# Attention and FFN layer on eight cores: probabilities turned by DMA transposes instead of by TensorE

## The chip, the cores and the metric

One Trainium2 chip, eight cores, the same program on each. The time is the device time in microseconds of the slowest core. Every core computes 512 of the 4096 tokens; no data goes from core to core.

## What is computed

```python
xn = _layernorm(x, axis=-1)
s = _L0_attn_ref(xn, Wqkv, bqkv, Wo, bo)                     # 16 heads of 32, causal, ALiBi
g = _silu(_L0_ffn_ref(xn, gate_up_packed, gate_up_scales, down_packed, down_scales))
x = x + s * g
...
scores = jnp.einsum('bhid,bhjd->bhij', q, k) * scale
scores = scores + alibi_causal_bias(s, NUM_HEADS)
attn = jax.nn.softmax(scores, axis=-1)
out = jnp.einsum('bhij,bhjd->bhid', attn, v)
```

x is 4 x 1024 x 512, float32. The FFN weights come as 4-bit codes with a scale per group of 128; it is `silu(gate) * up`, times the down weights, over its root mean square.

## The kernel before

**Number format.** Every matmul on values that must keep float32's exactness works on halves: a number is scaled and written as a float16 high part (ScalarE) and a float16 low part, the rest (VectorE or POOL). Products of two such operands take three matmuls per block (high-high, high-low, low-high; `products`, L650).

**Tiling.** A core has four query tiles of 128 rows. A *step* is one head and one query tile, 64 steps in all. Step n of a head handles the tile with `WIDTH` 256, 1024, 512 or 768 key columns, in this order (causal, so a tile needs only part of the keys). In step s:

- `scores(s)` (L731): TensorE multiplies q and k, which hold both halves on 128 partitions, into one of two PSUM slots. It runs two steps ahead.
- `masked_max(s)` (L1057): VectorE adds the distance bias, writes the negated scores to `scores_sb` (one place for each of the four tiles) and the row minimum to `mn`.
- `exponent(s)` (L865): ScalarE takes the exponential in place, with the row sums.
- `transposes(s)` (L744): TensorE turns each 128x128 block of float32 probabilities, up to four blocks a *unit*, into one of two PSUM banks `pt` (L647 in `fill_transposes`). The same two banks serve the units of the decoded weights (`turn_weights`, L665) and of the output (`turn_output`, L765). A unit waits until the unit two before it is read (`unit_free`).
- `unit_to_hi` (L839, L844) and `unit_to_lo` (L1002, L1010): ScalarE writes the high half of the unit to `pt_sb`, VectorE the low half. `pt_sb` holds four units.
- `times_values(s)` (L749): TensorE multiplies each turned block, high and low, as the stationary operand with the 64 columns of v halves of that head (L760). It runs two steps behind the scores' step, so `times_values(s - 2)` in step s.
- `head_out(h)` (L1068 on VectorE, L554 on POOL): once a head is done, its output is summed, scaled by the reciprocal of the row sums and biased.

**What fills TensorE.** Between these stand pieces of four matmuls or three (L655, `piece`): q and k of later head groups, the gate and up products of the 11 FFN tiles, and from step 48 the down product y. `fill_plan` (L65) spreads all 504 of them evenly over `steps + TAIL_WEIGHTS`, here 64 + 2 = 66 steps (`LAST`), with the q and k pieces at fixed steps. What ends in a step is read out by ScalarE and VectorE in the next one (`ENDED`). The decoding of the weights is tied to step numbers (`bits_at`, `diag_at`, `dec_at`).

**Queues.** Each engine runs a fixed list; the order is written out by hand. SP issues all DMAs. In its loop over heads (L471) it loads q and k of head h in eight DMAs (L490, L497) as soon as `slot_full` shows that head h - 2 has its scores. Ahead of head 14 it loads the output weights `wo_in` (1 MB, L481), which ScalarE splits one quarter a step from step `WO_AT` = 53 (`SPLIT_AT`, L837, VectorE L999). When the splits are done it loads the residual `xres` (1 MB, L503). POOL uses `xres` in `output_base` (L584), in steps `LAST - 3` and `LAST - 2` for the first two tiles, before its `head_out(15)`. After the loop TensorE projects with `wo_sb` (`project`, L769) and turns the last four heads (`turn_output(KT - 1)`, L825); VectorE and POOL multiply with the gates and add.

Of the kernel before, what the change touches and what calls it, by code (L numbers as in the profile page):

```python
# [17 lines left out]
ALU = mybir.AluOpType  # L18
# [7 lines left out]
P = 128  # L26
# [77 lines left out]
TAIL_WEIGHTS = [1.0, 1.0]  # L104
# [3 lines left out]
def gated_attention_ffn(nc, x, wqkv, colb_t, bv, wo, bo, gu_packed, gu_scales, dn_packed, dn_scales,  # L108
# [18 lines left out]
    UNITS_OF = [-(-w // 512) for w in WIDTH]  # L127
    H_UNITS = sum(UNITS_OF)
    OUT_STEP = {58: 0, 60: 1, 62: 2}

    def prob_base(s):

        return s // QT * H_UNITS + sum(UNITS_OF[:s % QT])

    def prob_units(s):
        return UNITS_OF[s % QT] if 0 <= s < STEPS else 0

# [67 lines left out]
    for s in range(LAST):  # L205
        if 1 <= s <= STEPS:
            for n in range(UNITS_OF[(s - 1) % QT]):
                unit["p", s - 1, n] = len(unit)
# [11 lines left out]

    def units_of(s):

        w = WIDTH[s % QT]
        return [(unit["p", s, n], (prob_base(s) + n) % 4, 4 * n, min(512, w - 512 * n) // P)
                for n in range(UNITS_OF[s % QT])]

    with ExitStack() as ctx:
# [29 lines left out]
        staged = x_region[:, 2048:3072].rearrange("p (c n) -> p c n", c=2)  # L257
        diag = [x_region[:, n * 1024:(n + 1) * 1024].bitcast(F16) for n in range(2)]
        gates = x_region[:, 0:QT * D].rearrange("p (t d) -> p t d", t=QT)
        wo_in = x_region[:, QT * D:QT * D + KT * D].rearrange("p (k d) -> p k d", k=KT)  # L260
        xres = x_region[:, QT * D:2 * QT * D].rearrange("p (t d) -> p t d", t=QT)
        xo = sb("xo", [P, QT, D], F32)
        scores_sb = sb("scores_sb", [P, sum(WIDTH)], F32)
        scores_of = [scores_sb[:, sum(WIDTH[:k]):sum(WIDTH[:k + 1])] for k in range(QT)]
# [3 lines left out]
        pt_sb = sb("pt_sb", [P, 4, 2, 512], F16)  # L268
        dist = sb("dist", [P, S], F32)
        tf = sb("tf", [P, 2, 512], F32)  # L270
        th = sb("th", [P, 2, 512], F32)
# [80 lines left out]
        unit_used = sem("unit_used")  # L352
# [86 lines left out]
        def _(sp):  # L439
# [31 lines left out]
            for h in range(HEADS):  # L471
# [28 lines left out]
            sp.wait_ge(split_hi, SPLITS)  # L500
            sp.wait_ge(split_lo, SPLITS)
# [8 lines left out]
        def _(pool):  # L510
# [103 lines left out]
            for s in range(LAST + 1):  # L614
# [6 lines left out]
                if s > QT and s % QT == 1 and s // QT <= HEADS:  # L621
                    head_out(s // QT - 1)
# [13 lines left out]
        def _(pe):  # L636
# [107 lines left out]
            def transposes(s):  # L744
# [518 lines left out]
```

## Time and profile before

| | us |
|---|---|
| Median of 3 runs (265.56 to 265.99) | 265.73 |
| The profiled execution | 266.23 |
| its span, slowest core (the eight: 262.6 to 264.4) | 264.4 |

The busy time of an engine is the time in which at least one of its instructions ran; TensorE's is modelled from pipelined matmuls. A row by line names the line, the engine, the operation and the tiles, then count, busy time and the mean of one, and the idle time ahead of it with what ended it. The granted TensorE clock is 1.00 in the whole loop and between 0.984 and 0.994 as a mean over the span of each core.

### The profile page before, as it was taken

How to read it: one execution, taken by the hardware profiler on the slowest of the kernel's cores; microseconds unless marked ns; L12 is line 12 of the kernel's file. 1: busy time of each engine (PE TensorE's matmuls, PEld its weight loads, DVE VectorE, ACT ScalarE, POOL GpSimd, SP SyncE). 2: the span in 40 equal slices, each digit the busy share in tenths (PEclk: the TensorE clock that was granted, in tenths of full speed). 3: DMA queues.
4: the chain of work that ended last, by engine and by line, in shares of the span. 5: the costliest groups of instructions: out<-in, count | busy, mean ns of one | idle time of the engine just before them, and what ended most of it. 6: DMA issues, size and time to landing. Idle time of an engine off the chain costs nothing.

```text
span 264.4 us, 5538 instructions; the slowest of 8 cores (262.6 to 264.4 us)
## 1 busy us (share of the span) xinstructions
PE 243.0 (92%) x1931; PEld 143.7 (54%) x1931; DVE 199.4 (75%) x429; ACT 180.7 (68%) x378; POOL 127.8 (48%) x157
## 2 busy tenths in 40 slices
PE   5298989999897979999999998999999999999994
PEld 2134534456564646666666664655666655666541
DVE  4377986677898898877788879797788668777335
ACT  2414357668978778976887986968787679678320
POOL 1012987825668258553162965647131331305783
PEclk9869999999999999999999999999999999999999
DMA  6998501220202020232011120202024210220004
GB/s 161 285 277 171 148 0 48 73 51 11 62 0 60 4 59 5 61 97 60 12 50 32 30 65 0 60 2 60 2 60 171 53 37 24 60 103 0 4 0 159
DMA packets 14763, 17.28 MB, mean 65 GB/s; under 512 B 3088, under 2 KB 9360, under 8 KB 14608
## 3 DMA queue, kind: packets, MB, share of 16 engines
q1 hardware_dynamic: 14736, 16.93, 23.7%
q8 instruction: 16, 0.26, 0.4%
q14 instruction: 11, 0.09, 0.1%
HBM read 9.58 MB, written 1.05 MB: 40 GB/s over the span
## 4 chain that ended last, share of the span: by engine, by line
PE 62%; DVE 14%; ACT 10%; issue 5%; DMA 4%; SPq 2%; POOL 1%; ACTq 0%; DVEq 0%; POOLq 0%
PE work L655 33%; PE pt L647 11%; PE ops L760 5%; DVE pt_sb L1010 4%; DMA h_region<-in_wqkv 3%; PE longs L740 3%; PE pt L676 2%; ACT scores_sb L870 2%; ACT pt_sb L844 2%; PE longs L774 2%; PE work L693 2%; PE shorts L740 1%; DVE xT L1008 1%; DVE scores_sb L1064 1%; PE work L774 1%
## 5 line engine op out<-in xcount | busy, mean ns | idle before, releaser
L1010 DVE SCALAR_TENSOR_TENSOR pt_sb<-pt,pt_sb 128x512 f16<-128x512 f32 (+1 forms) x96 | 54.8, 597 | 27.5 <-ACT pt_sb L844 27.0
L655 PE MATMUL work<-xT,wgu_sb 128*128 128x512 f16 x264 | 64.5, 379 | 0.3 <-POOL wgu_sb L533 0.3
L870 ACT ACTIVATE scores_sb<-scores_sb,mn 128x256 f32<-128x256 f32 (+1 forms) x64 | 52.7, 824 | 2.4 <-DVE mn L1064 2.4
L844 ACT ACTIVATE pt_sb<-pt 128x512 f16<-128x512 f32 (+1 forms) x96 | 46.4, 516 | 10.8 <-PE pt L647 10.6
L647 PE MATMUL pt<-ident,scores_sb 128*128 128x128 f32 x320 | 46.1, 274 | 1.1 <-DVE pt_sb L1010 0.7
L647 PEld LDWEIGHTS pt<-ident,scores_sb 128*128 128x128 f32 x320 | 37.1, 141 | 13.3 <-issue 5.4
L655 PE MATMUL work<-xT,wqkv_sb 128*128 128x512 f16 x144 | 35.1, 379 | 0.8 <-issue 0.6
L655 PEld LDWEIGHTS work<-xT,wgu_sb 128*128 128x128 f16 x264 | 23.6, 98 | 21.7 <-issue 0.8
L548 POOL TENSOR_TENSOR x_region<-ident,scales_in 128x512 f16<-128x512 f16 (+2 forms) x36 | 35.1, 989 | 0.1
L1064 DVE CUSTOM_DVE_ANT_0 scores_sb<-longs,dist 128x1024 f32<-128x1024 f32 (+1 forms) x32 | 34.3, 1073 | 0.0
L574 POOL TENSOR_TENSOR h_region<-th,h_region 128x512 f16<-128x512 f32 x11 | 12.7, 1158 | 40.4 <-ACT h_region L918 40.4
L655 PE MATMUL work<-wqkv_sb,h_region 128*128 128x512 f16 x132 | 31.4, 379 | 0.0
L760 PEld LDWEIGHTS ops<-vals,pt_sb 128*128 128x128 f16 x640 | 27.4, 98 | 4.5
L760 PE MATMUL ops<-vals,pt_sb 128*128 128x64 f16 x640 | 29.1, 193 | 0.0
L525 POOL TENSOR_TENSOR qk_nat<-tf,qk_nat 128x512 f16<-128x512 f32 x12 | 14.5, 1208 | 19.6 <-ACT qk_nat L863 19.6
L655 PE MATMUL work<-wqkv_sb,xT 128*128 128x512 f16 x84 | 19.2, 379 | 1.1 <-DVE xT L1008 1.1
L655 PEld LDWEIGHTS work<-xT,wqkv_sb 128*128 128x128 f16 x144 | 13.0, 98 | 13.3 <-issue 0.8
L676 PE MATMUL pt<-x_region,code_bits 128*128 128x128 f16 x132 | 13.1, 219 | 6.4 <-DVE wgu_sb L1010 4.3
L533 POOL TENSOR_TENSOR wgu_sb<-x_region,wgu_sb 128x512 f16<-128x512 f32 (+1 forms) x14 | 15.5, 1104 | 6.3 <-ACT wgu_sb L886 6.3
L655 PEld LDWEIGHTS work<-wqkv_sb,h_region 128*128 128x128 f16 x132 | 12.0, 98 | 11.6
L1064 DVE CUSTOM_DVE_ANT_0 scores_sb<-shorts,dist 128x256 f32<-128x256 f32 (+1 forms) x32 | 17.5, 546 | 0.1
L740 PE MATMUL longs<-k,q 128*128 128x512 f16 x64 | 17.4, 353 | 0.0
(87 smaller groups left out, 346.8 us busy)
## 6 DMA issues: line engine op xcount, KB each, us to landing
k<-qk_nat SPq DMA_DIRECT2D x64, 64.0 KB, 2.0
h_region<-in_wqkv SPq DMA_DIRECT2D x12, 256.0 KB, 8.7
q<-qk_nat SPq DMA_DIRECT2D x64, 32.0 KB, 1.9
x_region<-in_x SPq DMA_DIRECT2D x3, 512.0 KB, 10.0
x_region<-in_wo SPq DMA_DIRECT2D x1, 1024.0 KB, 6.7
x_region<-in_x SPq DMA_DIRECT2D x1, 1024.0 KB, 7.0
out<-x_region SPq DMA_DIRECT2D x4, 256.0 KB, 2.1
code_region<-in_gu_packed SPq DMA_DIRECT2D x1, 704.0 KB, 8.7
```

The costliest lines, as they stand in the source:

```text
L525: nc.gpsimd.tensor_tensor(qk_nat[:, buf, 1, cols], tf[:, i % 2, :], qk_nat[:, buf, 0, cols], ALU.subtract).then_inc(qk_lo, 1)
L533: nc.gpsimd.tensor_tensor(lo, staged[:, n % 2, 0:dec_width(d)], hi, ALU.subtract).then_inc(dec_lo, 1)
L548: nc.gpsimd.tensor_tensor(diag[k % 2][:, q * n * P:(q + 1) * n * P].rearrange("p (b e) -> p b e", b=n), ident16[:, :].unsqueeze(1).broadca ...
L647: mm = nc.tensor.transpose(pt[u % 2][:, i * P:(i + 1) * P], source(i), ident[:, :])
L655: mm = nc.tensor.matmul(dst, *terms[i], start=(i == 0), stop=(i == n - 1))
L676: mm = nc.tensor.matmul(pt[u % 2][:, b * P:(b + 1) * P], codes_of, diag[k % 2][:, block * P:(block + 1) * P], start=True, stop=True)
L740: mm = nc.tensor.matmul(slots[s % 2][:, c:e], q4[:, h % 2, i * P:(i + 1) * P], k4[:, h % 2, c:e], start=True, stop=True)
L760: mm = nc.tensor.matmul(dst, pt_sb[:, place, c, b * P:(b + 1) * P], vals[:, t, h * 2 * DH:(h + 1) * 2 * DH], start=(t == 0 and c == 0), st ...
L844: nc.scalar.activation(dst, src, ACT.Copy, scale=scale).then_inc(unit_hi, 1)
L870: nc.scalar.activation(scores_of[n], scores_of[n], ACT.Exp, bias=mn[:, s % 4:s % 4 + 1], scale=-1.0, accum_out=sums[:, h % 2, TILE[n]:TILE ...
L1010: nc.vector.scalar_tensor_tensor(out=dst, in0=src, scalar=scale, in1=hi, op0=ALU.mult, op1=ALU.subtract).then_inc(unit_lo, 1)
L1064: nc.vector.tensor_tensor_reduce(scores_of[n], slots[s % 2][:, 0:WIDTH[n]], dist[:, S - WIDTH[n]:S], -SLOPES[s // QT] / QK_SCALE ** 2, 3e3 ...
```

## The change

The row sums, maxima and exponentials stay. The probabilities are no longer turned by TensorE and halved afterwards. ScalarE writes the high half (Copy, float16) of the whole step from `scores_sb` to `p_nat`, VectorE the low half beside it, both untransposed. One DMA transpose a step, issued by SP, turns the 2 x `WIDTH` columns of 128 rows into `p_turned`. The value products take the blocks from there and run four steps behind the scores' step instead of two (`LAG`), so there are 68 steps. `scores_sb` has two places instead of four. SP's list is now: q and k of heads 0 and 1, then for each step the transpose, and behind the transpose of each head's first step the loads of the head two later. The output weights are loaded ahead of head 15 and the residual after the last transpose; both have other places in SBUF (the rings of the gate and up weights), and so has `th`.

```diff
-TAIL_WEIGHTS = [1.0, 1.0]
+LAG = 4
+TAIL_WEIGHTS = [1.0] * LAG
...
+        rings = wgu_sb[:, :, :, :, :].rearrange("p r c k n -> p r (c k n)").bitcast(F32)
+        wo_in = rings[:, 0, :].rearrange("p (k d) -> p k d", k=KT)
+        xres = rings[:, 1, :].rearrange("p (t d) -> p t d", t=QT)
...
# sync
-            for h in range(HEADS):
+            def load_head(h):
...
-                if h == HEADS - 2:
-
-                    sp.wait_ge(unit_full, unit["dec", DECS - 1] + 1)
-                    sp.wait_ge(dec_lo, len(staged_no))
+                if h == HEADS - 1:
+
+                    sp.wait_ge(work_full, number["up", 7] + 1)
                     sp.dma_start(wo_in, wo).then_inc(wo_loaded, 16)
...
-            sp.wait_ge(split_hi, SPLITS)
-            sp.wait_ge(split_lo, SPLITS)
+            def turn_probabilities(s):
+
+                n = s % QT
+                sp.wait_ge(p_lo, s + 1)
+                if s >= QT:
+                    sp.wait_ge(p_used, s - QT + 1)
+                sp.dma_start_transpose(p_blocks[n], p_halves[n]).then_inc(p_in[n], 16)
+
+            load_head(0)
+            load_head(1)
+            for s in range(STEPS):
+                turn_probabilities(s)
+                if s % QT == 0 and s // QT + 2 < HEADS:
+                    load_head(s // QT + 2)
+
+            sp.wait_ge(work_full, number["up", 9] + 1)
             x_own = x.rearrange("(n two p) d -> two p n d", two=2, p=P)[0]
             sp.dma_start(xres, x_own).then_inc(xres_in, 16)
...
# tensor: times_values
-                for u, place, b0, blocks in units_of(s):
-                    pe.wait_ge(unit_lo, split_no[u] + 1)
...
+                pe.wait_ge(p_in[n], 16 * (h + 1))
+                blocks = WIDTH[n] // P
+                for t in range(blocks):
+                    for c in range(2):
+                        mm = nc.tensor.matmul(dst, p_blocks[n][:, c * blocks + t, :],
...
# tensor: the loop
-                if 1 <= s <= STEPS:
-                    transposes(s - 1)
-
-                late = (s - 2) % QT == 0
-                if 2 <= s < STEPS + 2 and not late:
-                    times_values(s - 2)
+
+                late = (s - LAG) % QT == 0
+                if LAG <= s < STEPS + LAG and not late:
+                    times_values(s - LAG)
...
# scalar: exponent
+                act.wait_ge(exp_done, s + 1)
+                if s >= QT:
+                    act.wait_ge(p_in[n], 16 * h)
+                nc.scalar.activation(p_halves[n][:, 0:WIDTH[n]], scores_of[n], ACT.Copy,
+                                     scale=P_SCALE).then_inc(p_hi, 1)
...
# vector
-                if s >= QT:
-                    dve.wait_ge(unit_full, units_of(s - QT)[-1][0] + 1)
+                if s >= 2:
+                    dve.wait_ge(p_lo, s - 1)
...
+            def prob_to_lo(s):
+                n, w = s % QT, WIDTH[s % QT]
+                dve.wait_ge(p_hi, s + 1)
+                nc.vector.scalar_tensor_tensor(out=p_halves[n][:, w:2 * w], in0=scores_of[n], scalar=P_SCALE,
+                                               in1=p_halves[n][:, 0:w], op0=ALU.mult,
+                                               op1=ALU.subtract).then_inc(p_lo, 1)
...
             for s in range(LAST + 1):
+                if 1 <= s <= STEPS:
+                    prob_to_lo(s - 1)
                 if s + 1 < STEPS:
                     masked_max(s + 1)
-                if 1 <= s <= STEPS:
-                    for u, place, b0, blocks in units_of(s - 1):
...
-                if s > QT and s % QT == 1 and s // QT <= HEADS:
-                    head_out(s // QT - 1)
+                if s >= LAG + QT - 1 and (s - LAG) % QT == QT - 1:
+                    head_out((s - LAG) // QT)
```

## Rows read from the trace of the kernel before

**Rows 1.** The page, part 1: busy time, share of the span and instructions of each engine.
```profile
PE 243.0 (92%) x1931; PEld 143.7 (54%) x1931; DVE 199.4 (75%) x429; ACT 180.7 (68%) x378; POOL 127.8 (48%) x157
```

**Rows 2.** Busy time by stretch: loop to step 47, loop from step 48, tail.
```profile
core 1: us, PE busy (x) PEld busy (x) DVE busy (x) ACT busy (x) POOL busy (x), PEclk, DMA share, GB/s
50.20:201.70 151.50, 144.33 (x1275) 89.65 (x1274) 125.12 (x275) 121.78 (x260) 79.81 (x98) 1.00 0.16 45
201.70:249.70 48.00, 47.79 (x418) 30.13 (x417) 34.29 (x80) 33.64 (x74) 15.88 (x27) 1.00 0.15 41
249.70:264.40 14.70, 10.80 (x53) 4.98 (x50) 5.99 (x9) 2.58 (x5) 8.36 (x8) 0.96 0.20 73
```

**Rows 3.** The same view, windows of 20 us of the loop's first stretch.
```profile
60.00:80.00 20.00, 18.92 (x173) 11.29 (x169) 16.81 (x37) 17.47 (x38) 12.75 (x14) 1.00 0.09 23
80.00:100.00 20.00, 16.72 (x146) 10.48 (x146) 18.27 (x37) 16.27 (x34) 11.43 (x15) 1.00 0.15 39
100.00:120.00 20.00, 19.55 (x182) 12.23 (x179) 16.30 (x40) 16.90 (x37) 11.56 (x15) 1.00 0.20 56
120.00:140.00 20.00, 20.00 (x185) 13.03 (x184) 15.69 (x34) 15.77 (x34) 7.75 (x11) 1.00 0.14 37
140.00:160.00 20.00, 20.00 (x184) 12.69 (x182) 16.12 (x42) 17.30 (x39) 13.11 (x17) 1.00 0.16 42
160.00:180.00 20.00, 18.27 (x167) 11.16 (x166) 17.86 (x37) 14.63 (x32) 10.31 (x13) 1.00 0.09 22
180.00:200.00 20.00, 19.67 (x173) 12.19 (x171) 15.39 (x35) 16.27 (x37) 8.78 (x13) 1.00 0.21 57
```

**Rows 4.** Waits of the engines: us in total, times, longest.
```profile
DVE pt_sb L1010 <- ACT pt_sb L844: 27.0, 43, 1.6
```

**Rows 5.** Timeline of TensorE around eight transposes: start, duration, instructions.
```profile
204.63 1.04 PE L647 MATMUL pt<-ident,scores_sb 128*128 128x128 f32 x8
205.50 0.81 PE L655 MATMUL work<-wqkv_sb,h_region 128*128 128x512 f16 x3
```

**Rows 6.** Groups by line, shapes apart: halving instructions and the widest exponential.
```profile
L1010 DVE SCALAR_TENSOR_TENSOR pt_sb<-pt,pt_sb 128x512 f16<-128x512 f32 x64 | 42.7, 687 | 22.5 <-ACT pt_sb L844 22.3
L844 ACT ACTIVATE pt_sb<-pt 128x512 f16<-128x512 f32 x64 | 36.0, 586 | 9.1 <-PE pt L647 9.0
L870 ACT ACTIVATE scores_sb<-scores_sb,mn 128x1024 f32<-128x1024 f32 x16 | 18.3, 1144 | 1.1 <-DVE mn L1064 1.1
L1010 DVE SCALAR_TENSOR_TENSOR pt_sb<-pt,pt_sb 128x256 f16<-128x256 f32 x32 | 13.3, 417 | 5.1 <-ACT pt_sb L844 4.7
L844 ACT ACTIVATE pt_sb<-pt 128x256 f16<-128x256 f32 x32 | 12.0, 375 | 1.7 <-PE pt L647 1.6
L999 DVE SCALAR_TENSOR_TENSOR wo_sb<-x_region,wo_sb 128x512 f16<-128x512 f32 x4 | 2.7, 675 | 0.0
L837 ACT ACTIVATE wo_sb<-x_region 128x512 f16<-128x512 f32 x4 | 2.5, 629 | 0.0
```

**Rows 7.** Timeline of SP's DMA issues late in the loop.
```profile
180.81 2.43 SPq L497 DMA_DIRECT2D k<-qk_nat  x4
...
196.85 0.33 SPq L481 DMA_DIRECT2D x_region<-in_wo  x1
...
227.35 0.38 SPq L503 DMA_DIRECT2D x_region<-in_x  x1
```

**Rows 8.** DMA: the queue's packets and engine share; issues with KB, us to landing.
```profile
q1 hardware_dynamic: 14736, 16.93, 23.7%
...
k<-qk_nat SPq DMA_DIRECT2D x64, 64.0 KB, 2.0
...
x_region<-in_wo SPq DMA_DIRECT2D x1, 1024.0 KB, 6.7
```

**Rows 9.** Timeline of ScalarE: the first reading of the output weights.
```profile
216.52 0.62 ACT L837 ACTIVATE wo_sb<-x_region 128x512 f16<-128x512 f32 x1
```

**Rows 10.** Timeline of POOL: first and last instruction of two output bases.
```profile
242.85 1.28 POOL L590 TENSOR_TENSOR tf<-x_region,code_region 128x512 f32<-128x512 f32 x1
...
246.79 1.27 POOL L592 TENSOR_TENSOR x_region<-x_region,tf 128x512 f32<-128x512 f32 x1
```

More of the change, by code:

```diff
@@ L126, in gated_attention_ffn @@
     WIDTH = [(2 * i + 2) * P for i in TILE]
-    UNITS_OF = [-(-w // 512) for w in WIDTH]
-    H_UNITS = sum(UNITS_OF)
     OUT_STEP = {58: 0, 60: 1, 62: 2}
[L131 to L136, printed above, removed]
     batches = [("gu", t, min(4, GU_T - t), KT) for t in range(0, GU_T, 4)]
@@ L267, in gated_attention_ffn @@
         k4 = sb("k4", [P, 2, S], F16)
-        pt_sb = sb("pt_sb", [P, 4, 2, 512], F16)
+        p_nat = sb("p_nat", [P, 2 * sum(WIDTH)], F16)
+        p_turned = sb("p_turned", [P, 2 * sum(WIDTH)], F16)
+        p_halves, p_blocks = [], []
+        for k, w in enumerate(WIDTH):
+            a = 2 * sum(WIDTH[:k])
+            p_halves.append(p_nat[:, a:a + 2 * w])
+            p_blocks.append(p_turned[:, a:a + 2 * w].rearrange("p (b t) -> p b t", t=P))
         dist = sb("dist", [P, S], F32)
         tf = sb("tf", [P, 2, 512], F32)
-        th = sb("th", [P, 2, 512], F32)
         bv_sb = sb("bv_sb", [P, D], F32)
@@ L351, in gated_attention_ffn @@
         unit_lo = sem("unit_lo")
-        unit_used = sem("unit_used")
+        p_hi = sem("p_hi")
+        p_lo = sem("p_lo")
+        p_in = [sem(f"p_in{n}") for n in range(QT)]
+        p_used = sem("p_used")
         o_read = sem("o_read")
@@ L742, in scores @@
                 mm.then_inc(slot_full, 1)
-            def transposes(s):
-                pe.wait_ge(exp_done, s + 1)
-                for u, _, b0, blocks in units_of(s):
-                    fill_transposes(u, lambda b: scores_of[s % QT][:, (b0 + b) * P:(b0 + b + 1) * P], blocks)
             def times_values(s):
@@ L754, in times_values @@
                 dst = ops[:, i * 2 * DH:(i + 1) * 2 * DH]
[L755 to L763 removed]
+                pe.wait_ge(p_in[n], 16 * (h + 1))
[3 more added lines that the diff above has]
+                        mm = nc.tensor.matmul(dst, p_blocks[n][:, c * blocks + t, :],
+                                              vals[:, t, h * 2 * DH:(h + 1) * 2 * DH],
+                                              start=(t == 0 and c == 0), stop=(t == blocks - 1 and c == 1))
+                mm.then_inc(p_used, 1)
             def turn_output(k):
@@ L787, in _ @@
             for _ in range(WARM_UP):
-                nc.tensor.matmul(longs[:, 0:512], pt_sb[:, 0, 0, 0:P], pt_sb[:, 0, 0, :], start=True, stop=True)
+                nc.tensor.matmul(longs[:, 0:512], p_nat[:, 0:P], p_nat[:, 0:512], start=True, stop=True)
             pe.wait_ge(ident_in, 16)
@@ L814, in _ @@
                     scores(2)
-                if 2 <= s < STEPS + 2 and late:
-                    times_values(s - 2)
-                if prob_units(s - 1) == 2:
-                    turn_beside(s)
+                if LAG <= s < STEPS + LAG and late:
+                    times_values(s - LAG)
             pe.wait_ge(split_lo, SPLITS)
```

39 lines of the change are left out of this document (9 added, 30 removed).

## The prediction

> **What bounds it now.** I read the busy shares first, then the stretches, then the timeline of single engines. TensorE is busy 243.0 us of the span of 264.4 [rows 1]; VectorE and ScalarE stand at 75% and 68%. The kernel has three stretches [rows 2]: the prologue to 50.2 us; the softmax loop, of which the first 48 steps (gate and up products) fill 50.2 to 201.7 and the 18 steps of the down product 201.7 to 249.7; and a tail of 14.7 us. In the loop TensorE is busy 144.3 of 151.5 us and 47.8 of 48.0 us, all at the full granted clock: it sets the loop. In windows of 20 us [rows 3] the reader is to see that VectorE and ScalarE follow closely: two windows (from 80 and from 160 us) have TensorE at 16.7 and 18.3 us but VectorE at 18.3 and 17.9, so there VectorE sets the pace already. The waits say the same: VectorE's largest is 27.0 us for ScalarE's high half of the probabilities [rows 4], and that copy stands behind TensorE's transposes. With them gone this wait should mostly go.
>
> **TensorE.** Eight transposes start at 204.63 and the next matmul at 205.50 [rows 5]: 0.109 us each. There are 20 a head, 320 in all; the 640 value products stay as they are. First stretch: 240 x 0.109 = 26.2 us less, so 118 of work; second: 80 x 0.109 = 8.7, so 39.1.
>
> **VectorE.** The low halves cost 0.687 (512 columns) and 0.417 us (256) [rows 6], six per head: 3.58 us. Now there are four, 256, 1024, 512 and 768 wide; at the same slope (1.055 ns a column) 0.417 + 1.227 + 0.687 + 0.957 = 3.29. Their source moves from PSUM to SBUF; the same operation from SBUF takes 0.675 at 512 [rows 6], so I add nothing. Gain 0.29 us a head.
>
> **ScalarE.** The high halves cost 4 x 0.586 + 2 x 0.375 = 3.09 us a head; from SBUF 512 columns take 0.629 [rows 6], and with 0.82 ns a column the four take 2.94. The new wait for its own exp_done shows in no row of this engine; between nothing and 0.1 us each, 6 us on ScalarE over the loop, it stays inside the bounds of the fill below, and I take nothing. Gain 0.15 us a head: the two engines keep nearly all of their work.
>
> **The loop.** So TensorE falls below the others. 20 us hold 1.6 heads (12 heads in 151.5 us). For each window of [rows 3] I take the fullest engine after the edit (TensorE less 32 transposes, 3.5; VectorE less 0.47; ScalarE less 0.25): 17.2, 17.8, 16.7, 16.5, 17.1, 17.4, 16.2, together 118.9 of 140 us. No engine is filled wholly when it waits for two others. VectorE reached 91% in its fullest window [rows 3], TensorE 95% over the first stretch [rows 2]; I take 93%, between the two: 127.9 of 140, so 12 less, and 13 over 151.5. Ends: 100% gives -23 over the stretch; the 83% at which VectorE stands now (125.1 of 151.5) gives 143 of 140, or about 0. In the second stretch VectorE has 34.3 - 1.2 = 33.1 us, which now ends four steps before the loop, and those last steps hold only TensorE work (ten parts of three matmuls at 0.216, 6.5 us, and value products, 1.2): 33.1/0.93 + 7.7 = 43.3 against 48.0, so -4.7. The two extra steps add no work, the plan spreads the same 504 matmuls over 68.
>
> **Moved loads.** The output weights (1 MB) were issued at 196.85 [rows 7] and landed 6.7 us later [rows 8]; ScalarE first read them at 216.52 [rows 9], 13.0 us after they had landed. Now SP issues them behind the transpose of step 52, whose wait ends with VectorE's step 53, and ScalarE wants them in step 53. It gets there after an exponential of 1024 columns, 1.14 us [rows 6], the reading of its sum and a copy of 1.05, about 2.4 us; the load needs about 0.4 + 0.6 + 6.7 us. ScalarE stands for 5 us, with later exponentials behind it and VectorE's splits and next low half behind that; TensorE has about two steps in hand. I take +4 (ends 0 and 6). The residual x, as large, was issued at 227.35 [rows 7] and POOL first used it at 242.85 [rows 10]. Now it stands behind the last transpose on SP. POOL has two output bases (5.1 us, 242.85 to 248.06) ahead of the last head's scaling, which TensorE's last turn waits for; by 6.7 us for the load against 3.6 for a transpose of 384 KB it lands some 4 us after the last transpose, and with the 5.1 us the scaling comes some 8 us after its head is ready instead of at once. TensorE has 1.9 us of projection to cover it, and part of POOL's work after it only moves forward. I take +5 (ends 0 and +8). The removed waits on the decode units ahead of the weights cost nothing, as they were satisfied long before.
>
> **The new DMAs.** 64 transposes move 20.97 MB (128, 512, 256, 384 KB per head). SP spends 2.43 us on four k issues [rows 7], so 4.8 us on the eight q and k issues of a head, leaving about 7 of some 11.4 us for four transposes. At four plain issues of 0.6 us it would be idle half the time; at an issue for each block of 128x128 (40 a head, two halves of 20) it would need 24 us. The engines now carry 45 GB/s at 0.16 busy [rows 2], 281 GB/s when busy: 20.97 MB would take 75 us beside 32 for the rest, hidden. At the mean packet of today (1003 us of engine time over 14,736, 68 ns [rows 8]) 512-byte packets would give 174 + 32 us, 256-byte ones 348 + 32. I take the copies' rate, since SBUF to SBUF copies of 64 KB land in 2.0 us [rows 8] and 1 MB in 6.7; a 512 KB turn then lands in about 4.4 us, against nearly three steps of 2.7 us that the lag leaves. The estimate hangs on this value.
>
> **Sum.** -13 - 5 + 4 + 5 = -9 against the profiled execution of 266.2 us (span 264.4 and 1.8 around it): 257.2, and 256.7 against the median of 265.73, which is 0.5 lower. I say 257.
>
> **Rivals.**
> (a) SP's queue or the DMA engines behind it can't turn the probabilities as fast as the loop makes them. Place: the wait of the value products for p_in. It decides from about 190 us for all transposes and loads, that is below 133 GB/s for the transposes (20.97 MB in 158 us + 32). At 512-byte packets the loop is 206 us long: 50.2 + 206 + 17.7 + 1.8 = 276; at 256 bytes 450. For it: plain traffic shows nothing of how a transpose is cut, and each source row of it is spread over all 128 partitions. Against: the engines are 84% idle. The Trainium skill (DMA: Bandwidth & Descriptors, Why a DMA increments its semaphore by 16 and not by 1) says that up to trn2 an SBUF to SBUF transpose is pushed tile by tile, 32 sequencer cycles each; with 16x128 tiles and 1.2 GHz that would be an estimated 8.5 us of SP per head, 13.3 with q and k, and 283 us in all. No run so far shows it.
> (b) VectorE and ScalarE stay at today's 83%: the first stretch keeps its length, the second too (33.1/0.83 + 7.7 = 47.6 us), and the late loads, partly in idle time then, take 1 to 4: 267 to 270, say 268.
> (c) They fill to 97% and half of the late loads is hidden: -19 - 6 + 4 = -21, so 245.
> (d) The change does something else than it says: I see no sign; the transposes and their copies out of PSUM are gone from all three engines' code.
>
> **Chances.** Forecast (250 to 264) 0.41, (c) 0.17, (b) 0.14, (a) 0.28. Range: 244 to 281; below it lies a part of (c), above it more than half of (a)'s tail. 0.2% is 0.5 us, about what these measurements tell from no change. (b) splits into 0.02 faster, 0.04 the same and 0.08 slower. Faster: 0.41 + 0.17 + 0.02 = 0.60; same 0.04; slower 0.28 + 0.08 = 0.36.
>
> **What would show it.** Right: no transposes of scores on TensorE; its busy share in the loop near 80%; VectorE near 90% with its wait for ScalarE's high half under 10 us; a ScalarE wait for in_wo of about 5 us near step 53; POOL waiting for in_x near the end and TensorE idle ahead of the last turn. Each transpose lands within 6 us. Wrong: value products waiting for DMA p_turned, SP never idle, landing times that grow (rival a); the first stretch over 148 us with VectorE at 83% (b).

## The result and the profile after

The changed kernel takes 298.66 us (median of 4 runs, 298.10 to 299.10) against 265.64 beside it: 1.124 times as long (interval 1.1213 to 1.1268). The profiled execution spans 297.3 us on its slowest core. TensorE's granted clock is between 0.908 and 0.931 as a mean over the span of each core, where it was 0.984 to 0.994. One kernel below, early_few_light, had disturbed runs beside it; its time is given as its ratio by 265.6.

The page, part 1, of the changed kernel:

```profile
PE 228.5 (77%) x1611; PEld 113.8 (38%) x1611; DVE 213.2 (72%) x397; ACT 187.0 (63%) x346; POOL 140.4 (47%) x157
```

Set beside [rows 1], TensorE lost its 320 transposes, yet its busy time fell by 14.5 us only; VectorE's rose by 13.8 and ScalarE's by 6.3, though both have fewer instructions. Busy time by stretch, cut at the same events as [rows 2] (the first scores, the first down product, the first projection), and below it the same view in windows of 20 us, as [rows 3]:

```profile
core 1: us, PE busy (x) PEld busy (x) DVE busy (x) ACT busy (x) POOL busy (x), PEclk, DMA share, GB/s
49.60:216.46 166.86, 131.02 (x1038) 66.37 (x1037) 141.93 (x259) 130.79 (x243) 91.40 (x98) 0.94 0.70 130
216.46:273.09 56.63, 41.87 (x340) 21.90 (x337) 31.55 (x64) 30.94 (x59) 10.86 (x20) 0.91 0.69 136
273.09:297.30 24.21, 13.80 (x53) 5.94 (x51) 5.98 (x9) 2.58 (x5) 14.43 (x15) 0.86 0.15 56
...
80.00:100.00 20.00, 16.17 (x123) 8.44 (x121) 18.20 (x32) 16.36 (x31) 11.11 (x12) 0.83 0.67 105
100.00:120.00 20.00, 15.06 (x117) 6.91 (x115) 19.59 (x37) 15.74 (x29) 14.51 (x17) 1.00 0.67 120
120.00:140.00 20.00, 14.82 (x120) 8.02 (x121) 12.84 (x24) 14.29 (x27) 5.71 (x7) 0.83 0.81 173
```

All three stretches are longer: 151.5 to 166.9, 48.0 to 56.6, 14.7 to 24.2. TensorE now has some 20% idle in the loop. VectorE fills one window to 98% (from 100 us) and the next to 64%: the engine that sets the pace changes from window to window. The DMA share went from 0.16 to 0.70. TensorE's clock falls in some windows: part of their time is at 1.2 GHz and no longer at 2.4. The waits (us in total, times, longest; PEld is TensorE's loading of weights, SPq further on is SP's queue of instructions):

```profile
PEld longs L746 <- DVE mn L1060: 23.1, 21, 2.9
PEld shorts L746 <- DVE mn L1060: 19.3, 11, 9.1
PEld ops L760 <- DMA p_turned<-p_nat: 19.1, 12, 4.0
...
PE ops L760 <- DMA p_turned<-p_nat: 14.5, 11, 3.6
...
ACT wo_sb L833 <- DMA wgu_sb<-in_wo: 11.3, 1, 11.3
...
DVE wo_sb L995 <- ACT wo_sb L833: 9.7, 1, 9.7
...
DVE p_nat L1067 <- ACT p_nat L871: 8.2, 8, 1.9
...
PE pt L653 <- POOL xo L572: 6.4, 1, 6.4
```

VectorE's wait for the high half fell from 27.0 us [rows 4] to 8.2. In its place TensorE waits for three things: for VectorE's masked maximum ahead of the scores, for the DMA transposes ahead of the value products, and once each for the late loads. Each of the three has a place in the trace. (These lines are of the whole execution; a wait of PEld and the one of PE behind it are mostly the same time.)

**The late loads.** SP's timeline:

```profile
226.82 1.85 SPq L473 DMA_DIRECT2D wgu_sb<-in_wo  x1
```

And TensorE's, one line of the loop and two of the tail (in brackets the idle time before and what ended it):

```profile
239.84 0.61 PE L746 MATMUL shorts<-k,q 128*128 128x512 f16 x1 [8.63 <-DVE mn L1060]
...
281.63 1.12 PE L653 MATMUL pt<-ident,xo 128*128 128x128 f32 x4 [6.44 <-POOL xo L572]
282.54 6.25 PE L774 MATMUL longs<-wo_sb,xT 128*128 128x512 f16 x18
```

SP issued the output weights at 226.82, in 1.85 us where it took 0.33 [rows 7], and they landed 9.7 us later where they took 6.7 [rows 8]. ScalarE stood 11.3 us for them, VectorE 9.7 behind it, and TensorE, out of scores, 8.63. In the tail TensorE stood 6.44 us for POOL, which was late through the residual; the 18 matmuls behind that took 0.35 us each, at a granted clock partly at the lower level (a mean of 0.64 from 282.5 to 288.8).

**SP.** Its timeline over two heads in the middle of the loop (start, duration, instructions):

```profile
103.74 7.11 SPq L498 DMA_TRANSPOSE p_turned<-p_nat  x4
110.90 2.42 SPq L482 DMA_DIRECT2D q<-qk_nat  x4
113.36 3.17 SPq L489 DMA_DIRECT2D k<-qk_nat  x4
116.64 7.14 SPq L498 DMA_TRANSPOSE p_turned<-p_nat  x4
```

There is no gap in it. Four transposes take SP 7.1 us here, some 1.8 us each, where a plain load takes 0.6; with q and k (4.85 us where none of the eight is held up) that is 12 of the 12.9 us from one group of four to the next. Not every head is so: over the whole execution SP's transposes still wait 49.9 us for low halves, in 39 places. Added up over the first stretch, issues fill 145.9 of SP's 166.9 us, or 87%: 83.8 for 49 transposes (1.71 each), 61.1 for 100 loads of q and k, 1.0 for two others. An instruction of TensorE in the next head shows who pays, value products that stand 2.05 us for their block:

```profile
121.53 0.64 PE L760 MATMUL ops<-vals,p_turned 128*128 128x64 f16 x16 [2.05 <-DMA p_turned<-p_nat]
```

The queue's packets and share, as [rows 8], and two issues with their landing:

```profile
q1 hardware_dynamic: 98704, 37.91, 62.3%
...
k<-qk_nat SPq DMA_DIRECT2D x64, 64.0 KB, 2.0
...
p_turned<-p_nat SPq DMA_TRANSPOSE x64, 3.9
```

There are 83,968 packets more than before for 20.97 MB, so 250 bytes each. But a packet is far cheaper than the mean of before: (0.623 x 297.3 - 0.237 x 264.4) x 16 us over 83,968 is 23 ns. Together they fill the 16 engines for 122 us, at about 171 GB/s.

**VectorE.** The low halves, shapes apart (count, busy, mean ns), as [rows 6]:

```profile
L1067 DVE SCALAR_TENSOR_TENSOR p_nat<-scores_sb,p_nat 128x1024 f16<-128x1024 f32 x16 | 20.8, 1303 | 5.0 <-ACT p_nat L871 4.9
...
L1067 DVE SCALAR_TENSOR_TENSOR p_nat<-scores_sb,p_nat 128x768 f16<-128x768 f32 x16 | 16.9, 1054 | 1.3 <-ACT p_nat L871 1.3
...
L1067 DVE SCALAR_TENSOR_TENSOR p_nat<-scores_sb,p_nat 128x512 f16<-128x512 f32 x16 | 13.8, 862 | 2.0 <-ACT p_nat L871 2.0
...
L1067 DVE SCALAR_TENSOR_TENSOR p_nat<-scores_sb,p_nat 128x256 f16<-128x256 f32 x16 | 8.0, 501 | 0.0
```

59.5 us in all, where the sizes alone would give 52.6. The excess is in single instances. VectorE's timeline:

```profile
109.99 1.87 DVE L1067 SCALAR_TENSOR_TENSOR p_nat<-scores_sb,p_nat 128x1024 f16<-128x1024 f32 x1
...
116.72 0.93 DVE L1067 SCALAR_TENSOR_TENSOR p_nat<-scores_sb,p_nat 128x768 f16<-128x768 f32 x1
```

And POOL's over the same microseconds:

```profile
109.62 1.16 POOL L531 TENSOR_TENSOR qk_nat<-tf,qk_nat 128x512 f16<-128x512 f32 x1
110.73 2.17 POOL L554 TENSOR_TENSOR x_region<-ident,scales_in 128x256 f16<-128x256 f16 x2
...
114.09 1.28 POOL L554 TENSOR_TENSOR x_region<-ident,scales_in 128x256 f16<-128x256 f16 x2
```

The low half of 109.99 starts while POOL works on an instruction that reads two tiles of SBUF (the one of 109.62, until 110.78), and takes 0.65 us more than its undisturbed 1.22; for its first 0.79 us that POOL instruction was still running. The one at 116.72 begins when POOL has nothing of the kind, and takes its 0.93. All 64 low halves follow this, set against POOL's two-input instructions (TENSOR_TENSOR). In 42 cases none was running when the low half began. Their longest excess over the shortest of the same width is 0.03 us, though in 9 of them such an instruction began meanwhile. In the other 22 the excess is, on the mean, the time that POOL's instruction still had to run less 0.12 us (together 7.6 us for 10.2). So what counts is which of the two began first, and not how long they lie side by side. The halving instructions of before read their number from PSUM, and the 78 of them with 512 columns all took 0.68 to 0.69 us, POOL busy or not. POOL loses as well: its two instructions from 110.73, which began while the long low half was under way, take 2.17 us, the same two 1.28 us from 114.09. VectorE's decoding instructions, whose operands were in SBUF all along, vary in both kernels: 29.1 us together before, 34.4 now.

### The profile page after: what moved, and what is told of

It reads as the page before. It is cut to its first block, busy times and chain, and to the rows that moved or that the text cites. A ratio compares the mean times of both kernels' runs of the same rounds, so it can differ in the third digit from the quotient of the medians.

```text
span 297.3 us, 4862 instructions; the slowest of 8 cores (293.1 to 297.3 us)
## 1 busy us (share of the span) xinstructions
PE 228.5 (77%) x1611; PEld 113.8 (38%) x1611; DVE 213.2 (72%) x397; ACT 187.0 (63%) x346; POOL 140.4 (47%) x157
## 4 chain that ended last, share of the span: by engine, by line
DVE 26%; PE 24%; issue 16%; DMA 14%; ACT 8%; SPq 6%; POOL 4%; DVEq 0%; POOLq 0%; ACTq 0%
PE work L661 13%; DVE p_nat L1067 9%; DMA p_turned<-p_nat 8%; DMA wgu_sb<-in_wo 3%; PE ops L760 3%; ACT scores_sb L866 3%; DMA h_region<-in_wqkv 3%; PE longs L774 2%; DVE code_bits L1037 2%; SPq L498 2%; DVE scores_sb L1060 2%; PE work L699 2%; SPq L489 2%; SPq L482 2%; DVE xT L1004 1%
## 5 line engine op out<-in xcount | busy, mean ns | idle before, releaser
L661 PE MATMUL work<-xT,wgu_sb 128*128 128x512 f16 x264 | 71.0, 403 | 0.3 <-POOL wgu_sb L539 0.3
L1067 DVE SCALAR_TENSOR_TENSOR p_nat<-scores_sb,p_nat 128x256 f16<-128x256 f32 (+1 forms) x64 | 59.5, 930 | 8.3 <-ACT p_nat L871 8.2
L871 ACT ACTIVATE p_nat<-scores_sb 128x256 f16<-128x256 f32 (+1 forms) x64 | 47.1, 737 | 6.7 <-DMA p_turned<-p_nat 4.8
L760 PE MATMUL ops<-vals,p_turned 128*128 128x64 f16 x640 | 31.3, 200 | 14.5 <-DMA p_turned<-p_nat 14.5
L554 POOL TENSOR_TENSOR x_region<-ident,scales_in 128x512 f16<-128x512 f16 (+2 forms) x36 | 40.4, 1135 | 0.1
L760 PEld LDWEIGHTS ops<-vals,p_turned 128*128 128x128 f16 x640 | 28.4, 102 | 29.1 <-DMA p_turned<-p_nat 19.1
L580 POOL TENSOR_TENSOR h_region<-x_region,h_region 128x512 f16<-128x512 f32 x11 | 13.9, 1266 | 37.6 <-ACT h_region L919 37.6
L746 PE MATMUL shorts<-k,q 128*128 128x256 f16 (+1 forms) x32 | 11.0, 344 | 17.9 <-DVE mn L1060 17.7
L531 POOL TENSOR_TENSOR qk_nat<-tf,qk_nat 128x512 f16<-128x512 f32 x12 | 14.7, 1227 | 17.7 <-ACT qk_nat L859 17.6
L1004 DVE TENSOR_TENSOR xT<-pt,xT 128x512 f16<-128x512 f32 x12 | 8.0, 686 | 14.8 <-ACT xT L840 14.8
L661 PEld LDWEIGHTS work<-xT,wqkv_sb 128*128 128x128 f16 x144 | 12.8, 98 | 12.9 <-issue 0.8
L1091 DVE SCALAR_TENSOR_TENSOR x_region<-x_region,work 128x512 f32<-128x512 f32 x11 | 7.5, 686 | 12.0 <-ACT x_region L903 12.0
```

Of the source, the lines that this page charges most:

```text
L531: nc.gpsimd.tensor_tensor(qk_nat[:, buf, 1, cols], tf[:, i % 2, :], qk_nat[:, buf, 0, cols], ALU.subtract).then_inc(qk_lo, 1)
L554: nc.gpsimd.tensor_tensor(diag[k % 2][:, q * n * P:(q + 1) * n * P].rearrange("p (b e) -> p b e", b=n), ident16[:, :].unsqueeze(1).broadca ...
L580: nc.gpsimd.tensor_tensor(hT[i][:, 1, :], th[:, i % 2, :], hT[i][:, 0, :], ALU.subtract).then_inc(h_lo, 1)
L661: mm = nc.tensor.matmul(dst, *terms[i], start=(i == 0), stop=(i == n - 1))
L746: mm = nc.tensor.matmul(slots[s % 2][:, c:e], q4[:, h % 2, i * P:(i + 1) * P], k4[:, h % 2, c:e], start=True, stop=True)
L760: mm = nc.tensor.matmul(dst, p_blocks[n][:, c * blocks + t, :], vals[:, t, h * 2 * DH:(h + 1) * 2 * DH], start=(t == 0 and c == 0), stop=( ...
```

## The experiments

**Theories.** Beside the late loads, three causes for the longer loop: *SP* (its issue time per transpose), the *DMA engines* (the traffic of the transposes), *VectorE* (instructions from SBUF held up by POOL), and a fourth, the *order* (the low half now stands ahead of the masked maximum, with only two places for scores). Each kernel is the changed one with the edit shown. Ratios are against runs of the kernel before made beside it (medians 265.4 to 265.7). Stretches are given as first, second and tail, of the slowest core; the changed kernel has 166.9, 56.6, 24.2. The eight cores of one execution differ in the first stretch by up to 5 us, so differences of one or two are not read. As a mean of the eight, the first stretch is 166.8 us in the changed kernel, and 166.2 in early, 159.3 in early_few, 150.7 in early_few_light, 157.4 in stub, 156.1 in plain, 168.9 in early_order.

### early: the late loads ahead

```diff
-                if h == HEADS - 1:
+                if h == HEADS - 3:
                     sp.dma_start(wo_in, wo).then_inc(wo_loaded, 16)
...
             for s in range(STEPS):
                 turn_probabilities(s)
+                if s == 54:
+                    load_residual()
```

> The changed kernel with its two late loads issued earlier: the output weights ahead of head 13 instead of head 15, the residual behind the transpose of step 54 instead of step 63. If the two late loads each put their own stop on the path (TensorE stands 8.6 us for VectorE behind the output weights and 6.4 us ahead of the last turn), both stops go, the second stretch falls from 56.6 to about 47 us and the tail from 24.2 to about 15, and the whole is 279 to 283 us against 298.7. If the stops only hide a wait for the transposes, less than half of this is won and waits for p_turned grow: 290 or more. The first stretch stays at 167 us under both.

Measured: 283.75 us, 1.0702 (1.0655 to 1.0749), just above the range expected; stretches 167.9, 49.2, 14.9. The late loads cost 15 us: 7.4 in the second stretch and 9.3 in the tail, and taking them away changed nothing in the first (1.0 longer). The waits of value products for the transposes grew from 14.5 to 22.9 us.

### spread, both, early_after1: where q and k stand in SP's list

```diff
-                if s % QT == 0 and s // QT + 2 < HEADS:
-                    load_head(s // QT + 2)
+                if s // QT + 2 < HEADS:
+                    load_head(s // QT + 2, [s % QT])
```

(*spread*: two of the eight loads behind each transpose; *both*: this and early; *early_after1*: early, with all eight behind each head's second transpose, `s % QT == 1`.)

> The changed kernel with the eight q and k loads of a head issued two behind each of its four transposes instead of all behind the first. Theory A, place on SP: the 4.9 us of loads ahead of the widest transpose make it late (waits of the 16 products of the 1024 wide step for p_turned), so these waits go and the first stretch falls from 167 to about 158. Theory B, SP's total: four transposes and eight loads take 11.9 us a head wherever they stand; the stretch gains under 3 us. Theory C, VectorE's longer instructions set the step: no gain at all in the first stretch, under 2 us.

> Early loads and spread loads together. If the two act in different places their gains add: about 271 to 275 us, with the first stretch as in the run with spread loads alone and the tail as in the run with early loads alone. If SP's total is the bound, moving loads earlier only makes the transposes wait and the sum is over 279. In no case below 265.6, as VectorE's 142 us of work in the first stretch stay.

> The kernel with early loads, with the loads of a head behind the transpose of the head's second (widest) step instead of its first. SP's total stays at 11.9 us a head. If it is the place that costs (the widest transpose stands 4.9 us behind the loads), TensorE's waits of the 16 products fall and the first stretch gains 3 to 6 us: 278 to 281. If SP's total is the bound, the wait goes to the next transpose or to the k loads, and the time is within 1.5 us of 283.8.

Measured: spread 298.88 us, 1.1241 (1.1199 to 1.1282), stretches 166.8, 56.0, 25.1: no gain. both 290.85, 1.0963 (1.0895 to 1.1032), with 172.3, 53.7, 14.9: worse than early alone. early_after1 285.18, 1.0738 (1.07 to 1.0777), with 168.1, 53.2, 14.9. In spread TensorE's wait moved from one load to another:

```profile
PE shorts L746 <- DMA k<-qk_nat: 26.5, 11, 5.2
```

What is taken from the transposes' delay is paid by k. Of the three theories of *spread*, A (the place on SP) is out; that SP holds too much and that something else sets the pace are both left.

### stub and plain: no transposes, or copies of the same bytes

```diff
-                sp.dma_start_transpose(p_blocks[n], p_halves[n]).then_inc(p_in[n], 16)
+                sp.dma_start(p_turned_of[n][:, 0:16], p_halves[n][:, 0:16]).then_inc(p_in[n], 16)
```

(*stub*, from the second head on; in *plain* all columns are copied, unturned.)

> The changed kernel with the transposes of all heads but the first replaced by a plain copy of 16 columns with the same waits and semaphore (the first head's by plain copies of the whole), so the turned probabilities are not computed; everything else runs as in the changed kernel, its late loads too. If the transposes (SP's 1.5 to 2 us each and their landing) set the loop, the first stretch falls from 167 to 145 or less. If VectorE's instructions do, it stays above 157, and VectorE's low half stays at a mean of 930 ns, since POOL and not DMA traffic lengthens it; if DMA traffic lengthens it, the mean falls to 825 ns.

> The changed kernel with each transpose replaced by a plain copy of the same bytes from p_nat to p_turned (not turned, so the output is not the reference's). It splits the cost of the transposes into moving and turning. If SP's slot (1.5 to 2.0 us a transpose against 0.6 for a copy) and the 256 byte packets cost the time, this comes out like the run without transposes, a first stretch near 159 us. If the traffic itself does, it stays near 166.

Measured, one run each: stub 284.17 us (158.7, 53.1, 22.2), plain 284.02 us (156.0, 52.5, 24.3). Plain moves all 38 MB, with 23,952 packets on the queue, and its first stretch is no longer than without the traffic: the bytes by themselves cost nothing that these runs show. What both took away is most of SP's time for a transpose (0.5 us for a copy against 1.7), the small packets, and the longer landing (2.0 to 3.0 us in plain, a median of 3.9 in the changed kernel): 8 to 11 us of the first stretch. That is far less than the 22 expected if SP alone set the loop, and stub's 158.7 is on the side that was put down for VectorE (above 157): SP's time for transposes does not carry the whole excess. The low halves took 58.3 us in stub, so the DMA traffic doesn't lengthen them.

### early_few: the same transposes, fewer loads

Here SP keeps all 64 transposes and issues 2 loads a head for q and k, not 8. They carry the same bytes on 128 partitions, but not to the right places.

```diff
-                for quarter in range(4):
-                    sp.dma_start(q4[places[quarter], h % 2, :], qk_nat[rows, g % 2, quarter // 2, 0:TQ]
+                sp.dma_start(q4[:, h % 2, :], qk_nat[:, g % 2, 0, 0:TQ]).then_inc(q4_in[h % 2], 16)
...
+                sp.dma_start(k4[:, h % 2, :], qk_nat[:, g % 2, 0, TQ:TQ + S]).then_inc(q4_in[h % 2], 16)
```

> The kernel with early loads, with the q and k loads of a head as two DMAs on 128 partitions instead of eight on 32 (the same bytes; their contents are not what the scores need, so the output is not the reference's). SP then needs 7 + 1.2 us a head instead of 7 + 4.9. If SP's time is what makes the transposes late (in stretches SP goes from one issue to the next without a gap for 26 us), TensorE's 23 us of waits for p_turned fall under 8 and the first stretch from 168 by as much as without any transposes, to about 160; in all 274 to 277 us against 283.8. If the landing time of the transposes (3.9 us in the middle, the widest over 5) makes them late, the waits stay above 15 us and the gain is under 3.

Measured: 271.92 us, 1.024 (1.0196 to 1.0285), more gained than expected; stretches 159.8, 45.2, 14.9 against early's 167.9, 49.2, 14.9. Six issues of 0.6 us fewer per head took 12 us off, with every transpose still made, landing as late (median 3.7 us) and the DMA engines no less busy (65.2% of the span). The wait of the value products for the transposes, in early and then in early_few:

```profile
PE ops L764 <- DMA p_turned<-p_nat: 22.9, 13, 3.0
```
```profile
PE ops L759 <- DMA p_turned<-p_nat: 2.2, 1, 2.2
```

SP's timeline over a head of early_few:

```profile
98.79 10.58 SPq L493 DMA_TRANSPOSE p_turned<-p_nat  x4
109.41 0.58 SPq L481 DMA_DIRECT2D q<-qk_nat  x1
110.03 0.59 SPq L485 DMA_DIRECT2D k<-qk_nat  x1
111.11 8.78 SPq L493 DMA_TRANSPOSE p_turned<-p_nat  x4
```

The four transposes now stretch over 8.8 to 10.6 us, because SP waits between them for VectorE's low halves (81.1 us in 52 places): its issues fill 65% of the first stretch, and it is no longer the bound. It was SP's issue time, and neither the small packets nor the landing, as both are still there. The largest wait of TensorE is now the masked maximum (`longs`, 19.3 us).

### early_order: the masked maximum ahead of the low half

```diff
-                if s >= 2:
-                    dve.wait_ge(p_lo, s - 1)
+                if s >= QT:
+                    dve.wait_ge(p_lo, s - QT + 1)
...
-                if 1 <= s <= STEPS:
-                    prob_to_lo(s - 1)
                 if s + 1 < STEPS:
                     masked_max(s + 1)
+                if 1 <= s <= STEPS:
+                    prob_to_lo(s - 1)
```

(With four places for the scores; room for them was made by the bias of v.)

> The kernel with early loads, with four places for the scores again, so that VectorE takes the maximum of step s + 1 ahead of the low half of step s - 1, as before the change (to find room, the bias of v of the first 32 columns stands in for all heads, so the output differs by that). If the order matters (the exponential and TensorE's next scores wait for a maximum that now stands behind a low half, 28 us of TensorE's waits), the first stretch falls from 168 to 160 or less: 272 to 277 us. If VectorE's or SP's total work sets the step, it gains under 3 us.

Measured: 286.13 us, 1.0772 (1.0729 to 1.0816); stretches 171.4, 49.1, 15.0. The first stretch is 3.5 us longer than early's (2.7 as a mean of the cores). TensorE's wait of `longs` for the maximum fell from 14.4 to 5.7 us, and its wait for the transposes rose from 22.9 to 35.4. With SP full, an earlier maximum only makes the low halves, and so the transposes, later. Whether the order costs anything once SP is relieved was not run: in early_few, where TensorE waits 19.3 and 13.9 us for maxima (`longs` and `shorts`), it stays open.

### early_light, stub_light, early_stub_light, early_few_light: less work on POOL

```diff
+                e = P if k < 2 else P // 16
                 nc.gpsimd.tensor_tensor(
-                    diag[k % 2][:, q * n * P:(q + 1) * n * P].rearrange("p (b e) -> p b e", b=n),
+                    diag[k % 2][:, q * n * P:(q + 1) * n * P].rearrange("p (b e) -> p b e", b=n)[:, :, 0:e],
```

POOL lays a sixteenth of the scale columns from the third batch on, in the changed kernel with early, with stub, with both, and with early_few.

> The kernel with early loads, with POOL's laying out of the scales cut to a sixteenth of its columns from the third batch on (so most of the decoded weights are not the reference's). Theory C: a VectorE instruction with both operands in SBUF and a POOL instruction with two operands in SBUF don't run at the same time, so the low halves (now read from SBUF, 59.5 us against 52 worked out from today's PSUM reads) and the decoding are stretched by POOL. With less POOL work the low halves average 860 ns or less instead of 930, decoding instructions with them, and the first stretch falls from 168 by 6 us or more: 274 to 278 us. Rival: SP and the landing of the transposes hold the step; then the low halves shrink but the stretch by less than 3 us, and the waits for p_turned grow from 23 us.

> The changed kernel without its transposes (as in the run without them: copies of 16 columns from the second head on) and with POOL's laying out of the scales cut to a sixteenth from the third batch on. If SP with the transposes and VectorE stretched by POOL are the two causes in the first stretch, it falls below the 151.2 us of the kernel before, to about 148 (158.7 less what POOL stretches). If it stays above 155, a third cause is left, such as the order on VectorE or the lower granted clock.

> Early loads, no transposes (copies of 16 columns from the second head on) and POOL's laying out of the scales cut: all three causes out at once; what is left is the exchange of TensorE's 320 transposes against nothing. If the causes are the whole difference, the first stretch is 147 us as in the run without early loads, the second 45 to 47, the tail 15: 258 to 261 us, below the kernel before by 2 to 3 per cent. If a fourth cause is left, it is above 264.

> Early loads, q and k of a head in two DMAs, and POOL's laying out of the scales cut to a sixteenth from the third batch on (outputs as in the runs with these edits, not the reference's); all 64 transposes are made. If SP's issue time and POOL's hold on VectorE are the two causes in the loop and the transposes on the DMA engines cost nothing by themselves, this equals the run without transposes, 262.0 us within 1.5, with a first stretch near 149. If landing times or DMA traffic cost something of their own, it is 265 or more; if the POOL effect and SP's are the same idle time counted twice, it stays near 270.

The expectations of stub_light, early_stub_light and early_few_light were met within 3 us; early_light gained half of what was expected (4.3 us of the first stretch, where 6 or more was to show the theory and under 3 its rival).

| kernel | us | ratio (interval) | first | second | tail |
|---|---|---|---|---|---|
| early_light | 280.26 | 1.0531 (1.0483 to 1.0579) | 163.6 | 51.5 | 14.9 |
| stub_light | 276.28, one run | | 147.2 | 54.3 | 22.1 |
| early_stub_light | 261.99 | 0.9853 (0.9816 to 0.9889) | 148.7 | 46.3 | 14.9 |
| early_few_light | 263, by its ratio | 0.9903 (0.9866 to 0.994) | 151.9 | 45.0 | 14.9 |

Beside a full SP the lighter POOL gives 1.7 points of the ratio (early to early_light), and the wait for the transposes rises to 28.9 us. With the queue relieved it gives 3.4 (early_few to early_few_light), and without transposes 11.5 us of the first stretch (stub to stub_light). So VectorE and SP hide each other's excess. VectorE's busy time went from 214.3 to 203.3 us between early_few and early_few_light. The low halves have only a little of it (58.5 to 57.5; 59.2 to 55.2 between early and early_light). The decoding instructions have the rest, for example these, of early_few and then of early_few_light:

```profile
L1036 DVE SCALAR_TENSOR_TENSOR code_bits<-code_region,code_bits 128x256 uint32<-128x256 uint32 x7 | 7.6, 1083 | 0.2
L1041 DVE TENSOR_SCALAR code_bits<-code_bits 128x512 uint32<-128x512 uint32 x7 | 6.5, 922 | 0.2
```
```profile
L1037 DVE SCALAR_TENSOR_TENSOR code_bits<-code_region,code_bits 128x256 uint32<-128x256 uint32 x7 | 4.5, 648 | 0.2
...
L1042 DVE TENSOR_SCALAR code_bits<-code_bits 128x512 uint32<-128x512 uint32 x7 | 4.2, 596 | 0.2
```

The same two instructions shrink by 40% and 35% when POOL's laying of scales is short. What these runs don't separate is the hold-up of VectorE from POOL's own time: a lighter POOL also delivers q, k and weights sooner. Nor do they undo something that the change brought. The kernel before lays out the same scales, and its decoding took 29.1 us; the lighter POOL brings it to 27.4, below that. The kernel before was not run with a lighter POOL, so these ratios are not against a kernel with the same relief.

With the late loads early, the queue relieved and POOL light, the changed kernel takes 1% less than the kernel before, and without any transposes 1.5%. Both leave out work that the kernel needs, part of it work that the kernel before also does. Without that relief of POOL, early_few is still 2.4% slower (2.0 to 2.9). So of the 33 us that the change lost, the late loads have 15 and SP's queue 12, by runs that take each away; for the last 6 no run takes away what the change added. The 8 us by which the low halves are stretched in the changed kernel lie there, and so does the order. The best complete version is early, 7% slower than the kernel before. Fewer loads for q and k would need another layout of them, which wasn't tried.

## Why the prediction was wrong

Forecast 257.2 for a profiled execution, whose span is 1.8 us less: prologue 50.2, then 151.5 - 13 = 138.5, 48 - 5 + 4 = 47.0 and 14.7 + 5 = 19.7 us. The measured stretches are 166.9, 56.6 and 24.2 after 49.6.

| us | forecast | measured | the difference, by the runs |
|---|---|---|---|
| first stretch | 138.5 | 166.9 | SP 8.1 (early to early_few), a lighter POOL 7.9 (early_few to early_few_light), 13.4 left (151.9), less 1.0 (early) |
| second | 47.0 | 56.6 | late weights 7.4 where 4 were forecast, SP 4.0, a lighter POOL 0.2, 2.0 left |
| tail | 19.7 | 24.2 | residual 9.3 where 5 were forecast |

**"The new DMAs" is the step that failed.** I took the copies' rate and four plain issues of 0.6 us per head. An issue of a transpose takes SP 1.7 us on the mean, 7.1 a head where the queue is full, and the 7 us that "are left of some 11.4" were just what they needed, with nothing over for a wait. (By its own 4.8 and 2.4 us SP would have been idle for 37% of a head, and not "half the time".) This is rival (a) in its place (the queue, and the value products' wait for p_turned), though not by the packets. They were as short as its second case, 250 bytes, yet took 23 ns each and not 68, so the DMA engines stayed below the loop's length, and its 276 and 450 us had no basis. The Trainium skill (DMA: Bandwidth & Descriptors, Why a DMA increments its semaphore by 16 and not by 1), by which up to trn2 a transpose is pushed tile by tile, led to an estimate of 8.5 us a head; the trace has 7.1, and 12 with q and k for its 13.3. The sum is near, the growth with width is not: by that estimate an issue takes 0.85 us for the narrowest step and 3.4 for the widest, and the medians here are 1.48 and 1.98, so the nearness of the sum is in part luck. The error of judgement was to set idle DMA engines against it: they say nothing about the queue ahead of them.

**"Their source moves from PSUM to SBUF; ... so I add nothing" failed too.** The base was four output-weight splits in a stretch where POOL was in no one's way. In the loop POOL is busy half the time. The low halves came to 3.72 us a head for 3.29, 6.9 us over the 64 steps. The 7.9 us in the table are what a lighter POOL gives, mostly through decoding, and not the price of this step, which no run takes away by itself. I had no rival for it, though the trace of before already held its signs: a decoding instruction of 192 columns took 876 ns where the same with 256 took 437. The Trainium skill (SBUF — State Buffer, SBUF: two separate sides) has the rule that VectorE and POOL share one pair of ports, that an operation of VectorE with two inputs in SBUF needs it against one of POOL that reads SBUF, and that whichever begins first blocks the other. The trace agrees: of the 22 low halves that began under a running POOL instruction 18 were stretched by more than 0.05 us, the 42 others by at most 0.03, and the PSUM-sourced halves of before never.

**The fill of 93% was not reached**, not even with the late loads, SP's load and part of POOL's work out: early_few_light has VectorE at 132.4 of 151.9 us, 87%, ScalarE at 85%, and TensorE still waits 17.6 us for maxima (`longs`). Of the 13.4 us of the table some 4 are work: 132.4 us for the fullest engine, with POOL light, where the forecast's windows come to 128.7. The other 9 or so are the share, 6 points too hopeful; it was chosen from the fullest window of an engine for a loop in which three wait for one another. Part of it may be the clock (0.97 there), which falls behind TensorE's idle pieces, and part the order on VectorE; no run isolates either.

**The wait for its own exp_done** was put at nothing, with 0.1 us a step as the bound. ScalarE's copy begins 0.03 us after the instruction ahead of it ends (median), where the halving of before, which had nothing new to wait for, began 0.10 before that end: 0.13 us a step, 8 over the loop. So ScalarE's busy time in the first stretch rose from 121.8 to 129.8 us (early_few_light) where a small fall was forecast. It is not the fullest engine, and no run shows what this cost.

**The late loads** were right as a mechanism and too small, 7.4 for 4 and 9.3 for 5 us. ScalarE stood 11.3 us, not 5, since the issue began late, took 1.85 us, and the load landed after 9.7 instead of the 6.7 that I took from a quiet queue. That the transposes made it land late is not shown: in the other runs it was issued in 0.6 us, but for one of 1.1, and landed after 6.3 to 8.2, and the 8.2 stand in stub, without transposes. In the tail the lower clock adds to POOL's lateness.

**What held.** That TensorE's work falls below the others' held, though with 131.0 us of the first stretch for 118 forecast: about 8 of the 13 are the lower clock (131.0 at a mean of 0.94 would be 123 at full; gate and up matmuls took 403 ns for 379 before), and the other 5 say, as an estimate, that a transpose freed less than 0.109 us. ScalarE's copies came out at 0.84 and 1.06 us for 768 and 1024 columns, by the slope. The wait for the high half fell below 10 us. The slowest transpose landed after 6.2 us, where 6 was said. These steps alone give no forecast, as the time hung on the one that was called so: "the estimate hangs on this value".

## What to carry to other kernels

Price a new DMA three times: its bytes, its packets, and the time that the issuing queue needs for it, and add the last to what that queue already does per iteration; idle DMA engines say nothing about a full queue. When operands move from PSUM to SBUF, look at what POOL does at that time, and take durations from a stretch where it is as busy as there. Before counting a relief as a cause, ask whether the change brought what it takes away, or run the old kernel with the same relief. When two queues are near full, undo one cause with the others out of the way, as each hides what the other costs (the lighter POOL gave 1.7% beside a full SP and 3.4% beside a relieved one).

## What the runs showed of the hardware

- A DMA transpose from SBUF to SBUF held SP for 1.2 to 3.1 us (median 1.6) and landed after 2.4 to 6.2 us, while a plain copy of 64 KB held it for 0.6. The time on SP grew far less than the width: medians 1.48, 1.72, 1.51 and 1.98 us for 256, 512, 768 and 1024 columns of probabilities, twice as many with both halves, and the shortest 1.17, 1.22, 1.46 and 1.84.
- Its packets are 250 bytes, at 23 ns each against a mean of 68 ns for the plain traffic of before; the 16 engines moved 171 GB/s of it when busy. Turned, the 20.97 MB filled them for 122 us; copied plainly (plain) for 57, (0.423 x 282.2 - 0.237 x 264.4).
- A low half, with two SBUF inputs, was stretched by the time that a two-input operation of POOL already under way still had to run, less 0.12 us (1.22 to 1.87 us at 109.99; 22 of 64), and not by one that began after it (at most 0.03 us). The halving instructions with one input in PSUM were never stretched. Decoding instructions with a single SBUF input went from 922 to 596 ns when POOL had less to do.
- TensorE's clock, at its full 2.4 GHz through the whole loop before, had pieces at 1.2 GHz in three of the seven windows of 20 us from 60 us on. TensorE had stood idle ahead of each: 2.6 us from 81.9, 3.6 from 130.7, 2.8 from 170.4; the clock fell at 85.6, 133.4 and 174.4.
